# One indirect scatter for the fills, and a new order at the start of a vision tower with routed experts

## The diff under test

- The 65 transfers of empty rows become one indirect scatter of GpSimd, 65 partitions of 64 x 71 numbers each. It is issued ahead of the last group's row scatters, and its source is set with memsets while group 10 runs. VectorE computes one start per partition.
- The loads of the start are reordered over two queues, and the batch norm waits only for its own.
- TensorE starts the first convolution before the class token's state, second turn and router product; VectorE routes the class token within the first turn of the pipeline. ScalarE takes the class token's two roots between the scalings of the image parts.
- The router's bias is folded into its weights (the turned rows get a one added), and ScalarE copies the logits from PSUM, where VectorE added the bias.
- Counting (ranks, ranked, counted) moves ahead of the scores and masks.
- Fewer fillers: 14 and 2 for 18, 6 and 8 ahead of stage A, 1 for 4 at the end of the gap ahead of stage B.

```diff
-        PADS_SP, PADS_ACT = 28, 56
-
-        def pad_extents(eng, lo, hi, done):
-
-            at_once = 8
-            regs = [eng.alloc_register(f"pad{lo}_{k}") for k in range(at_once)]
-
-            def pad(at, n):
-                eng.load(regs[0:n], pad_row[0:1, bass.ds(at, n)])
-                for k in range(n):
-                    first = eng.snap(regs[k], min_val=0, max_val=SLOTS - HALF)
-                    eng.dma_start(slots[bass.ds(first, HALF)], empty[0:HALF, 0:ROW0]).then_inc(done, 16)
-            if hi - lo >= at_once:
-                with eng.Fori(0, (hi - lo) // at_once) as n:
-                    pad(n * at_once + lo, at_once)
-            if (hi - lo) % at_once:
-                pad(hi - (hi - lo) % at_once, (hi - lo) % at_once)
-
         block = ctx.enter_context(nc.Block())
 
...
+            def load_x(q, n):
+                y = part_rows(n)
+                sp.dma_start(raw[q][:, y, :], x[q].rearrange("p (y x) -> p y x", x=IMG)[:, y, :]
+                             ).then_inc(x_in[q][n], 16)
+            sp.dma_start(bn_s[:, 0:4], bn).then_inc(bn_in, 16)
+            load_x(0, 0)
+            for dst, src in ((cl[:], cls_rows), (kc[:], consts), (wq[:], wqkv), (bqr[:], bqkv_row)):
                 sp.dma_start(dst, src).then_inc(consts_in, 16)
-            for q in range(PAIRS):
-                for n in range(PARTS):
-                    y = part_rows(n)
-                    sp.dma_start(raw[q][:, y, :], x[q].rearrange("p (y x) -> p y x", x=IMG)[:, y, :]
-                                 ).then_inc(x_in[q][n], 16)
-            sp.wait_ge(zeroed, 9)
...
-            sp.wait_ge(s_tbl, PADS)
-            pad_extents(sp, 0, PADS_SP, filled)
-
-            sp.wait_ge(filled, 16 * (PADS_ACT + 1))
-            sp.wait_ge(filled_pool, 16 * (EXT - PADS_ACT))
+            sp.wait_ge(filled, 16)
+            sp.wait_ge(padded, 16)
...
+            def pad_ends():
+
+                pool.wait_ge(s_tbl, PADS)
+                pool.wait_ge(pads_set, 3)
+
+                nc.gpsimd.indirect_dma_start(
+                    slots, bass.IndirectOffsetOnAxis(pad_at[0:EXT, 0:1], 0),
+                    pad_rows.rearrange("p n c -> p (n c)"), None).then_inc(padded, 16)
+
             for g in range(GROUPS):
+                if g == GPP + 2:
+                    pool.wait_ge(s_conv, 2 * GPP)
+                    pool.memset(pad_rows, 0.0).then_inc(pads_set, 1)
+                    pool.wait_ge(pads_set, 1)
+                    pool.memset(pad_rows[:, :, DEST:DEST + 1], FAR).then_inc(pads_set, 1)
+                    pool.memset(pad_rows[:, :, RANK1:RANK1 + 1], FAR).then_inc(pads_set, 1)
+                if g == GROUPS - 1:
+                    pad_ends()
                 pool.wait_ge(s_rows, ROWS * (g + 1))
                 pool.wait_ge(s_pos, POS * (g + 1))
                 for t in range(TILES):
                     nc.gpsimd.indirect_dma_start(
                         slots, bass.IndirectOffsetOnAxis(posi[home(g)][:, t:t + 1], 0),
                         rows[home(g)][:, t, :], None).then_inc(s_sent[home(g)], 16)
...
-            pool.wait_ge(s_tbl, PADS)
-            pad_extents(pool, PADS_ACT, EXT, filled_pool)
...
-            cls_after(pe, "kk", "vv")
-            pe.matmul(ps_k[:, 0:P], ck2[0:1, 0, :], ck2[0:1, 1, :], start=True, stop=True
-                      ).then_inc(cls_step, 1)
-            cls_after(pe, "hn2")
-            pe.transpose(ps_turn[0:C, 0:P], cb[:, 11, :], ident).then_inc(cls_step, 1)
-            cls_after(pe, "hn2T")
-            pe.matmul(ps_q[:, 0:E], ck2[0:C, 0, :], wrs[0:C, 0:E], start=True, stop=True
-                      ).then_inc(cls_step, 1)
+            def cls_outer(g):
+
+                if g == 0:
+                    cls_after(pe, "kk", "vv")
+                    pe.matmul(ps_k[:, 0:P], ck2[0:1, 0, :], ck2[0:1, 1, :], start=True, stop=True
+                              ).then_inc(cls_state, 1)
+                    cls_after(pe, "hn2")
+                    pe.transpose(ps_p[0:C, 0:P], cb[:, 11, :], ident).then_inc(cls_step, 1)
+
+            def cls_logit(g):
+
+                if g == 0:
+                    cls_after(pe, "hn2T")
+                    pe.matmul(ps_q[:, 0:E], ck2[0:C, 0, :], wrs[0:C, 0:E], start=True, stop=True
+                              ).then_inc(cls_step, 1)
+
+            def cls_ready(g):
+
+                if g == 0:
+                    cls_after(pe, "logitb")
+                    pe.wait_ge(cls_state, 2)
+                    pe.wait_ge(fold, 8)
+                    pe.wait_ge(fold_r, 4)
+
             def taps(g):
...
-            cls_after(pe, "logitb", "state0")
-            pe.wait_ge(fold, 8)
             pe.wait_ge(setup_v, SETUP_V)
-            pipeline((0, taps), (1, values), (0, turn_h), (1, q),
-                     (1, scores), (3, ranks), (2, turn_hn2), (1, products),
-                     (2, router), (1, attend), (0, turn_hn))
+            pipeline((0, taps), (0, cls_outer), (1, cls_ready), (1, values), (0, turn_h), (1, q),
+                     (3, ranks), (1, scores), (2, turn_hn2), (1, products),
+                     (2, router), (1, attend), (0, turn_hn), (0, cls_logit))
 
 
             def keep_busy(n):
@@ -778,14 +804,12 @@
                     pe.matmul(ps_turn[:, :], ident, kc[:, 0:W], start=True, stop=True)
             pe.wait_ge(s_hn2T, GROUPS)
             pe.wait_ge(s_pos, POS * GROUPS)
-            keep_busy(18)
+            keep_busy(14)
             pe.wait_ge(tbl_in_row, 16)
             for p in range(HOMES):
                 pe.wait_ge(s_sent[p], GROUPS // HOMES * TILES * 16)
-            keep_busy(6)
-            pe.wait_ge(filled, 16 * (PADS_ACT + 1))
-            pe.wait_ge(filled_pool, 16 * (EXT - PADS_ACT))
-            keep_busy(8)
...
-            keep_busy(4)
+            keep_busy(1)
...
+                v.wait_ge(fold_r, 2)
+                for b in range(2):
+                    d = halves_of[b]
+                    v.tensor_tensor(wrs[d, d], wrs[d, d], offset_r[d], ALU.add).then_inc(fold_r, 1)
...
-            def logits(g):
-                v.wait_ge(s_lmm, g + 1)
-                if later(g):
-                    v.wait_ge(s_topi, TILES * g)
-                v.tensor_tensor(logit[:], ps_q[:, :].rearrange("p (t e) -> p t e", e=E), all_tiles(brr[:]),
-                                ALU.add).then_inc(s_logit, 1)
-
...
-                     (1, masked(0)), (3, ranked), (1, masked(1)), (3, counted),
-                     (1, states(0, 2)), (2, logits), (0, roots1),
-                     (1, states(2, STEPS)), (0, scaled1), (3, picked), (1, residual), (3, slots_summed),
+                     (3, ranked), (1, masked(0)), (3, counted), (1, masked(1)),
+                     (1, states(0, 2)), (0, roots1),
+                     (1, states(2, STEPS)), (0, scaled1), (0, cls_rest), (3, picked), (1, residual), (3, slots_summed),
...
-            act.wait_ge(consts_in, 11 * 16)
-            act.activation(bn_s[:, 4:5], bn_s[:, 3:4], ACT.Sqrt, bias=kc[:, K_EPS:K_EPS + 1]).then_inc(bn_std, 1)
+            for dst, src in ((cw[:, 0:TAPS], conv_w), (linT[:], lin_w), (cw[:, TAPS:TAPS + 1], conv_b), (lb[:, 0:1], lin_b)):
+                act.dma_start(dst, src).then_inc(taps_in, 16)
+            act.wait_ge(bn_in, 16)
+            act.wait_ge(zeroed, 1)
+            act.activation(bn_s[:, 4:5], bn_s[:, 3:4], ACT.Sqrt, bias=epsf[:]).then_inc(bn_std, 1)
             def cls_std(s, tag):
...
-            for n in range(PARTS):
-                normalise(0, n)
+            normalise(0, 0)
+            cls_std(0, "")
+            normalise(0, 1)
             cls_std(4, "2")
+            normalise(0, 2)
+            normalise(0, 3)
+            act.wait_ge(consts_in, 6 * 16)
...
-                act.copy(hn2T[:], ps_turn[:, :]).then_inc(s_hn2T, 1)
+                act.activation(hn2T[:], ps_turn[:, :], ACT.Identity, bias=onef[:]).then_inc(s_hn2T, 1)
+
+            def logits(g):
+                act.wait_ge(s_lmm, g + 1)
+                if later(g):
+                    act.wait_ge(s_topi, TILES * g)
+                act.copy(logit[:].rearrange("p t e -> p (t e)"), ps_q[:, :]).then_inc(s_logit, 1)
...
-                     (2, hn2_back), (0, square1), (2, hn2_keep), (0, keys), (0, hn_back), (0, rest_of_images))
-
-            act.wait_ge(s_tbl, PADS)
-            pad_extents(act, PADS_SP, PADS_SP + 8, filled)
+                     (2, hn2_back), (0, square1), (2, logits), (2, hn2_keep), (0, keys), (0, hn_back), (0, rest_of_images))
 
```

More of the change, by code:

```diff
@@ L99 @@
 K_EPS = K_PRIOR + TILES * TILES
-K_COLS = K_EPS + 1
+K_PBASE = K_EPS + 1
+K_COLS = K_PBASE + 1
 assert K_COLS >= W
@@ L125, in constants @@
     k[:, K_EPS] = EPS
+    k[:EXT, K_PBASE] = k[0, K_BASE:K_BASE + EXT]
     return k.astype(np.float32)
-CLS = ("mean xc sq ss std rstd hn turned hnT qkv qkvb qk dot att h2 kk vv outer state0 "
+CLS = ("mean xc sq ss std rstd hn turned hnT qkv qkvb qk dot att h2 kk vv "
```

(163 more changed lines are left out.)

## What the kernel has to compute

```python
h = tok(x)            # batch norm, 3x3 depthwise convolution + conv_b, then @ lin_w.T + lin_b
h = concatenate([cls_tok, h], axis=1)                   # 4 images, 1 + 4096 tokens, 64 channels
z = layernorm(h)
q, k, v = split(z @ Wqkv + bqkv, 3)
h = h + ((q @ k.T) / 8 * M) @ v                         # M[i, j] = 0.99 ** (i - j) for i >= j
z = layernorm(h)
logits = z @ Wr + br
top, idx = top_k(logits, 2); gates = softmax(top)
h = h + sum over the 2 experts e: gate * (relu(z @ W1[e] + b1[e]) @ W2[e] + b2[e])      # 64 experts
```

## Where the time went without the edit

| what | before |
|---|---|
| time, median of three (all three) | 833.18 us (833.02 to 833.5) |
| profiled execution, its time / its span | 832.6 / 830.9 us |
| busy share PE / DVE / ACT / POOL | 83% / 71% / 52% / 56% |
| 100 to 250 us: busy PE / DVE / ACT in 150 | 140.4 / 137.6 / 85.8 us |
| one group in that stretch (q's first score product at 183.31, again at 200.06) | 16.75 us |
| first bias step of ScalarE after the first convolution | at 33.13 us |
| first turn of stage A | at 372.65 us |
| fillers between stages A and B | start 603.03, 5.20 us |
| load of all expert weights, 6144 KB | 19.4 us |

### One profiled run, no edit

How to read it: one execution, slowest core, us unless ns; L and a number is a source line. 1 busy time by engine, 2 the same in 40 slices (tenths; PEclk the granted TensorE clock), 3 DMA queues, 4 the chain that set the end, 5 groups by cost and what they waited for, 6 DMA issues and landing times.

```text
span 830.9 us, 18587 instructions
## 1 busy us (share of the span) xinstructions
PE 686.2 (83%) x5072; PEld 460.0 (55%) x5072; DVE 593.4 (71%) x2296; ACT 435.5 (52%) x1518; POOL 464.1 (56%) x462
## 2 busy tenths in 40 slices
PE   2499999999999962879988777988799999999930
PEld 1245665566556652337756555755367777777620
DVE  5236899998999987616777778888357877778720
ACT  4357655656565621029867766674145555555500
POOL 0000445555455445804777777666717777777775
PEclk9889999999999985899999999899899999999975
DMA  8312499960000530222333333221042222222200
GB/s 261 91 27 53 129 186 174 162 100 20 16 20 19 201 139 16 58 47 65 88 80 80 77 71 77 70 63 29 2 112 78 77 80 75 74 75 75 77 20 0
DMA packets 90016, 65.68 MB, mean 79 GB/s; under 512 B 39481, under 2 KB 81380, under 8 KB 89684
## 3 DMA queue, kind: packets, MB, share of 16 engines
q1 hardware_dynamic: 72642, 46.35, 26.6%
q0 software_dynamic: 14656, 17.92, 7.5%
q10 hardware_dynamic: 2642, 0.52, 0.3%
HBM read 30.33 MB, written 33.24 MB: 77 GB/s over the span
## 4 chain that ended last, share of the span: by engine, by line
PE 36%; DVE 24%; ACT 12%; issue 10%; POOL 10%; DVEq 3%; ACTq 2%; DMA 1%; SPq 1%; POOLq 0%
PE ps_turn L778 10%; ACT norms L1456 6%; POOL second_rows L584 6%; POOL out L593 4%; PE ps_k L815 4%; PE ps_q L815 4%; DVE img L1363 3%; PE ps_conv L640 3%; DVE posf L1040 2%; PE ps_q L694 2%; DVE pick L1035 2%; PE ps_conv L798 1%; DVE img L1370 1%; PE ps_q L686 1%; PE ps_v L829 1%
## 5 line engine op out<-in xcount | busy, mean ns | idle before, releaser
L568 POOL DMA_INDIRECT slot_rows<-rows,posi x128 | 142.6, 1114 | 177.3 <-DVE rows L1048 141.3
L778 PE MATMUL ps_turn<-kc 128*128 128x512 f32 x416 | 219.4, 628 | 13.2 <-DMA slot_rows<-empty 5.2
L584 POOL DMA_INDIRECT second_rows<-img,ydst x160 | 159.1, 994 | 88.0 <-issue 45.7
L593 POOL DMA_INDIRECT out<-img,ydst x160 | 156.5, 978 | 66.5 <-issue 45.7
L1363 DVE SCALAR_TENSOR_TENSOR img<-b2s,img 64x64 f32<-64x64 f32 (+1 forms) x544 | 148.3, 283 | 61.0 <-issue 32.0
L1563 ACT COPY work<-wall 128x192 f32 x216 | 58.8, 349 | 76.6 <-issue 57.3
L778 PEld LDWEIGHTS ps_turn<-kc 128*128 128x128 f32 x416 | 69.9, 200 | 39.5 <-issue 33.3
L1456 ACT ACTIVATE norms<-norms 128x64 f32<-128x64 f32 x256 | 61.6, 243 | 45.4 <-DVE norms L1083 45.4
L1525 ACT ACTIVATE img<-img 128x64 f32<-128x64 f32 x160 | 56.8, 427 | 0.0
L1456 ACT ACTIVATION_READ_ACCUMULATOR norms<-norms 128x1 f32 x256 | 48.2, 188 | 0.0
L640 PE MATMUL ps_conv<-img,wtap 128*64 128x512 f32 x192 | 47.1, 643 | 0.4 <-issue 0.4
(11 more groups left out here) (249 smaller groups left out, 1396.0 us busy)
## 6 DMA issues: line engine op xcount, KB each, us to landing
second_rows<-empty SPq DMA_DIRECT2D x1, 10800.0 KB, 84.8
img<-second_rows SPq DMA_DIRECT2D x40, 270.0 KB, 2.9
wall<-experts SPq DMA_DIRECT2D x1, 6144.0 KB, 19.4
img<-slot_rows SPq DMA_DIRECT2D x96, 35.5 KB
second_rows<-img,ydst POOLq DMA_INDIRECT x160, 2.4
out<-img,ydst POOLq DMA_INDIRECT x160
img<-slot_rows SPq DMA_DIRECT2D x128, 17.8 KB
work<-x SPq DMA_DIRECT2D x4, 512.0 KB, 5.8
```

The lines of the kernel that those rows point to most:

```text
L568: nc.gpsimd.indirect_dma_start(slots, bass.IndirectOffsetOnAxis(posi[home(g)][:, t:t + 1], 0), rows[home(g)][:, t, :], None).then_inc(s_se ...
L584: nc.gpsimd.indirect_dma_start(slots1, bass.IndirectOffsetOnAxis(ydst[r][:, k:k + 1], 0), xin[r][:, k, :], None, bounds_check=last_slot, o ...
L593: nc.gpsimd.indirect_dma_start(out_rows, bass.IndirectOffsetOnAxis(ydst[r][:, k:k + 1], 0), xin[r][:, k, ACC:ROW1], None, bounds_check=las ...
L778: pe.matmul(ps_turn[:, :], ident, kc[:, 0:W], start=True, stop=True)
```

## Measured

New time over old: 0.9779, so faster.

The changed kernel takes 815.1 us, the median of four runs (814.03 to 815.41), against 833.34 us (833.02 to 833.77) for the kernel before: a ratio of 0.9779, 95% interval 0.9762 to 0.9795. That is 18.2 us less. The profiled execution spans 812.8 us where it spanned 830.9.

The account below looks back on a forecast made before the run. Nothing was taken to bound the whole kernel, so four stretches were priced: minus 8.5, 7, 12.5 and 2, giving 833.2 - 30 = 803. It predicted 804 us, range 794 to 818.

Parts of the forecast that it names:

- four terms: Start minus 8.5, groups minus 7, handover to stage A minus 12.5, second handover minus 2; sum minus 30 us.
- the handover from the token groups to stage A: Between last group and stage A: one early scatter starts loads near 354.5, not 365.28; with two fillers, minus 12.5 us.
- The way to slower: Long scatter's 18 KB rows through one DMA engine, some 60 us; handover ends near 400, kernel about 852; slower 0.04.
- The start: Up to the first bias step: reordered loads and scalings bring that step from 33.1 to near 24; minus 8.5 us.
- only the fold products gate the first convolution: In the start: fold products ahead of the first convolution still gate it, so it starts near 15.5, not 26.06.
- The bias step's gate by ScalarE: In the start: four scalings of 1.26 each behind the second root, near 19, put the first bias step near 24.
- The groups: Token groups of 16.75 us each: counting moved and logit addition off VectorE; 14 groups at 0.5, minus 7 us.
- The steady gain: In each token group: 0.5 us off 16.75, as TensorE's own 15.7 leaves little more.
- Moving the counting into the shadow of ScalarE's copy: In each token group: counting moved into the queries' copy (0.59) hides up to 0.6 us.
- Stage B: Second handover: three fillers fewer, 5.20 for four, but rows arrive only some 3 after the issue; minus 2 us.
- three fillers fewer: Second handover, ahead of stage B: four fillers take 5.20 us; dropping three gives minus 2 us.
- a lower clock in a side sentence: After the shorter fillers: a lower granted clock may take back two or three us; not in the sum.

## Looking back

### Why the prediction was right and where it was wrong

The kernel went from 833.3 us to 815.1. The forecast was 804 in a range of 794 to 818: the direction held and the range holds the time, but the sum of -30 was 12 too large. One of its four terms was met, and three were too large.

**What made the kernel faster.** The main cause is the handover from the token groups to stage A: 12.2 of the 18.1 us. From the last slot pick to stage B's first load it went from 269.79 us to 257.62. The forecast was -12.5, for the reason that the loads of stage A wait for 65 fill transfers, which three engines issue for some 24 us, and that one scatter of 1.2 MB lands within the eight row scatters behind it. The trace has it so: the scatter landed 10.3 us after its issue, ahead of the last rows, and the loads started 20.6 us after the last pick where they had started 31.7 us after it, 11.1 earlier against the 10.8 of the forecast.

The two edits there need each other, which the forecast did not price apart. With the 65 transfers put back alone the stretch took 269.81 us and the kernel 825.88; with the old filler counts put back alone the stretch took 263.58 and the kernel 820.98 (the kernel before took 834.57 beside them). By the stretch the scatter is worth 6.2 us by itself, the shorter fillers nothing, and the two together 12.2. By the fourth turn of stage A it is 6.0, 1.0 and 10.9. The stretch varies by 2 us among three executions that share the new handover, and the execution with the 65 transfers was the slowest of its four, so a small worth of the fillers by themselves is not excluded. Once the loads come early, 14 of the old fillers stand between the last landing and TensorE's first turn, which came 33.1 us after the last pick; with two it came at 24.2. In the kernel before, the eight fillers behind the last fill held the first turn to 39.1 us after the last pick, and with two it came at 36.4, but by the fourth turn only 1.0 us of that was left.

That -12.2 meets -12.5 so closely is in part luck. The first turn came 14.9 us earlier, more than forecast; TensorE then worked at half clock (granted clock 0.50 from 354 to 358), and the fourth turn was 10.9 earlier.

**The way to slower** that the forecast named, the scatter's long rows going through one DMA engine in some 60 us, did not come: 10.3 us.

**The start: -8.5 forecast, -4.6 measured.** The step that failed is that only the fold products gate the first convolution, near 15.5. It started at 21.25, and TensorE's wait was for the shifted copy of the image part. The forecast gave that copy no place in the sum. It was issued at 9.34 behind the image loads, 4 MB in all, on one queue, and the chain of waits gives it 11.18. Whether its place in the queue or the bandwidth it shared with the loads held it is not separated. With the second pair's four loads issued behind that copy, the convolution started at 17.20, the first bias step at 25.71 instead of 28.63, the first pick came 8.1 us earlier than in the kernel before, and the kernel took 810.25 us (0.9729 of the kernel before, against 0.9779). The forecast also had the convolution (15.5) and the bias step (24) 1.7 us too early. The constants may be the reason, though no run tests it: they now stand behind two image parts, and the last of them released VectorE's sums at 10.49, where in the kernel before they had all landed by 7.8. The bias step's gate by ScalarE (four scalings behind the class token's second root) was right: in that run it comes within 0.1 us of them.

**The groups: -7 forecast, -1.2 measured.** Two steps failed, and a gain that the forecast did not have hid part of it: the last three intervals, where the pipeline drains, took 39.86 us instead of 42.55. No run tells what shortened them.

- The steady gain was sized at 0.5 a group and is 0.31: the interval went from 16.75 to 16.44 us. Moving the counting into the shadow of ScalarE's copy did take TensorE's wait for that copy away (6.7 us over ten groups before). But other waits took its place, which the forecast lacked. Counting now waits for VectorE's one-hot rows, which idles the products for about 0.15 us a group, and the router product waits 5.1 us over nine groups for VectorE's second mask, 0.53 in most groups. TensorE's busy time in a group is unchanged (140.4 of 150 us at 16.75 is 15.7, 143.3 of 150 at 16.44 is 15.7), so its idle time went from 1.07 to 0.73 and no further. VectorE now does its two counting additions (0.28 each) ahead of the second mask, one of which stood behind it before; that this is what makes the mask late is likely and was not tested. How much of the 0.31 is the counting and how much the logits on ScalarE was not separated.
- A wait that the change created was overlooked. A one-off set-up of spare extents, seven small VectorE operations, hangs on the counting of one group. With the counting moved between the two masks it holds the second mask; TensorE idled 2.25 us for it, the granted clock fell to 0.50 (1.2 GHz) for the ten us after, and that one interval took 22.02 us instead of 16.5. With the set-up moved behind the second mask, and nothing else, the interval was 16.45, the clock stayed at 1.00, the stretch from first to last pick was 6.15 us shorter than in the kernel before, and the kernel took 809.8 us (0.9709 of the kernel before). So this one placement costs some 5.5 us, more than the eleven steady intervals before it gained (3.5). Most of that is the clock and not the wait: in one of four executions with the same wait, 2.26 us there, the clock stayed at 1.00 and the interval was 17.93, only 1.5 over 16.45. In the other three the clock fell and the interval took 20.64 to 22.29. The Trainium skill (TensorE: Matmul & The Clock Gate, section What's actually happening) says that the clock is set by how busy TensorE has been recently; the traces agree in three executions, with an idle of 2.25 us followed by 0.50, and in the fourth the clock held through the same idle.

**Stage B: -2 forecast, -0.1 measured.** The step that failed is that three fillers fewer bring the first turn, and with it the end, forward. The first turn did come 2.87 us after the first load, where it had come 4.72 after. But TensorE then worked at half clock: the granted clock is 0.50 from 585 to 591, and the first turn's four products took 1.11 us, not 0.60. The third turn came 9.83 us after the first load, against 9.96, and from there both kernels run one unit in 4.70 us. From the first load to the end took 227.4 to 228.1 us in the four executions with one filler, and 227.6 and 228.4 in the two with four, so a term under 1 us cannot be told from none. The forecast had two or three us for a lower clock in a side sentence and left it out of the sum. The half clock is the likely reason that the term is missing; no run separates it.

### What to carry to other kernels

When a queue has latency-critical copies in the middle of a prefetch, issue only the prefetch that is needed ahead of them: here 2 MB of it in front of one small copy cost the first convolution 4 us. When an operation is moved ahead in an engine's order, look at what is attached to it, one-off work above all, and at who waits for the next operation; here 1.6 us of small work held TensorE, which cost 1.5 us where the clock held and 4.2 to 5.8 where it dropped. Filler products belong in the wait and not behind it: after a wait is shortened, count again how many run after its release.

### What the runs showed of the hardware

- An idle of 2.25 us of TensorE between busy stretches was followed by 0.50 of the clock for some ten us of nearly full work (264 to 274), though the clock had been 1.00 from 100 to 263. In four executions with the same order of work and the same idle (2.25 or 2.26 us), that interval took 22.02, 22.29, 20.64 and 17.93 us. In the last of them the granted clock stayed at 1.00, so the same short idle drops the clock in one execution and not in another.
- One indirect scatter of 65 rows of 18 KB took GpSimd 0.96 us, as much as one of 128 rows of 284 bytes. From issue to landing it took 10.3 us with row scatters behind it: 1.18 MB in that time is 115 GB/s, where the load of the expert weights (6144 KB in 19.4 us) ran at 324.
